# First chunk split in halves, one norm tile on VectorE, every second chunk's sums on GpSimd, and new orders

## The diff under test

Three edits of the work, and new lists:

1. The last of chunk 0's four tiles is normed by DVE (stage last tile), right behind rest norm; ACT's rest does two tiles instead of three.
2. Tiles 2 and 3 of chunk 0 are turned into the bank quad[:, 3] (lead) instead of ps_t, when odd.0 has read that bank. xh and xl of chunk 0 are made in two halves of 256 columns (on DVE first half and turn.0), and up.0.0 multiplies them one after the other, three matmuls of 256 columns each.
3. For chunks 1, 3, 5 and 7 of attention z sums is done by POOL, as three additions (columns 0 to 3 of each head with 4 to 7, then halves of that, then the last two), in the space of wb, which is free by then.
4. All five lists of ORDER are written anew. Nothing else of a stage changes.

```diff
+FIRST, SECOND = slice(0, TOK // 2), slice(TOK // 2, TOK)
+BY_PAIRS = (1, 3, 5, 7)
...
-        "norm.0 rest.0 first_w1h.0 first_w1h.1 first_w1h.2 turn.0 norm.1 load.0 first_w1h.3 up.0.0 turn.1 up.0.1 "
+        "norm.0 rest.0 first_w1h.0 first_w1h.1 turn.0 norm.1 first_w1h.2 first_w1h.3 up.0.0 turn.1 up.0.1 load.0 "
...
+        z4 = wb[:, 0:2].rearrange("p k (m h d) -> p (k m) h d", m=2, h=HEADS)
+        z2 = wb[:, 2].rearrange("p (n h d) -> p n h d", n=NT, h=HEADS)
...
+                if stage == "z sums":
+                    mine = heads(qk[:, i % 2, :, 0, :])
+                    k = 2 * BY_PAIRS.index(i)
+                    pool.wait_ge(s_exp, 2 * i + 2)
+                    wait(pool, s_ze, i)
...
+                    pool.tensor_tensor(z4, mine[:, :, :, 0:4], mine[:, :, :, 4:8], ALU.add).then_inc(s_pairs, 1)
+                    pool.wait_ge(s_pairs, k + 1)
+                    pool.tensor_tensor(z2, z4[:, :, :, 0:2], z4[:, :, :, 2:4], ALU.add).then_inc(s_pairs, 1)
+                    pool.wait_ge(s_pairs, k + 2)
+                    pool.tensor_tensor(zs[:, 0].rearrange("p (n h) -> p n h", n=NT), z2[:, :, :, 0], z2[:, :, :, 1],
+                                       ALU.add).then_inc(s_zs, 1)
...
-                    for n in range(1, NT):
+                    for n in range(1, NT - 1):
...
-                    act.activation(as_tiles(xh[:, i % XT]), turned(i), ACT.Copy).then_inc(s_hi, 1)
+                    if i == 0:
+                        act.activation(xh[:, 0, FIRST], ps_t[:, FIRST], ACT.Copy).then_inc(f_hi, 1)
+                        act.activation(xh[:, 0, SECOND], lead[:, SECOND], ACT.Copy).then_inc(s_hi, 1)
+                    else:
+                        act.activation(as_tiles(xh[:, i % XT]), turned(i), ACT.Copy).then_inc(s_hi, 1)
...
+                if stage == "last tile":
+                    dve.wait_ge(r_nmr, 1)
+                    dve.tensor_scalar(xn[:, 0, NT - 1], X[:, 0, NT - 1], rstd[:, 0, NT - 1:], nmr[:, 0, NT - 1:],
+                                      ALU.mult, ALU.add).then_inc(r_last, 1)
...
+                if stage == "first half":
+                    dve.wait_ge(f_hi, 1)
+                    dve.tensor_tensor(xl[:, 0, FIRST], ps_t[:, FIRST], xh[:, 0, FIRST].bitcast(F32), ALU.subtract).then_inc(f_lo, 1)
+                if stage == "turn" and i == 0:
+                    dve.wait_ge(s_hi, 1)
+                    dve.tensor_tensor(xl[:, 0, SECOND], lead[:, SECOND], xh[:, 0, SECOND].bitcast(F32), ALU.subtract).then_inc(s_lo, 1)
...
+                        if i == 0 and n == NT // 2:
+                            pe.wait_ge(s_od, 1)
+                        to = lead if i == 0 and n >= NT // 2 else ps_t
+                        ins = pe.transpose(to[:, n * P:(n + 1) * P], xn[:, i % XN, n], ident[:])
...
+                    if f == 0 and j == 0:
+                        pe.wait_ge(s_w1, 1)
+                        for half, lo in ((FIRST, f_lo), (SECOND, s_lo)):
+                            pe.wait_ge(lo, 1)
+                            pe.matmul(ps_h[0][:, half], w1h[:, 0, 0:P], xh[:, 0, half], start=True, stop=False)
+                            pe.matmul(ps_h[0][:, half], w1h[:, 0, 0:P], xl[:, 0, half], start=False, stop=False)
+                            ins = pe.matmul(ps_h[0][:, half], w1l[:, 0, 0:P], xh[:, 0, half], start=False, stop=True)
+                        ins.then_inc(s_u, 1)
+                        continue
```

## What the kernel has to compute

```python
x = x + 0.5 * ffn(layernorm(x))
x = x + attn(layernorm(x))
x = x + 0.5 * ffn(layernorm(x))

def attn(x):                              # 16 heads of 8 features
    q, k, v = heads(x @ Wq.T + bq), heads(x @ Wk.T + bk), heads(x @ Wv.T + bv)
    q_prime, k_prime = feature_map(q), feature_map(k)   # exp(x R - 0.5 |x|^2), x / sqrt(8)
    kv = einsum('bhnd,bhne->bhde', k_prime, v)
    z = 1.0 / (sum(q_prime, axis=-1) + 1e-08)
    return einsum('bhnd,bhde,bhn->bhne', q_prime, kv, z) @ Wo.T + bo

def ffn(x):                               # hidden size 512
    # m1, m2: for each batch, products of 4 even and 4 odd token rows
    h = gelu(x @ W1.T + scale * x @ m1.T + b1)
    return h @ W2.T + scale * h @ m2.T + b2
```

## The kernel as it stood

| | us |
|---|---|
| median of 3 runs | 168.94 (168.44 to 169.96) |
| profiled execution, its own time | 168.41 |
| span of the profiled execution, first to last instruction | 166.7 |

### One profiled run, no edit

One profiled execution on the slowest core, in us unless ns is written; L12 is line 12 of the kernel. 1 busy time (PEld: TensorE's weight loads), 2 busy tenths in 40 slices (PEclk: granted clock), 3 DMA queues, 4 the chain that ended last, 5 costly groups with the idle time before them and its releaser, 6 DMA issues.

```text
span 166.7 us, 3400 instructions
## 1 busy us (share of the span) xinstructions
PE 156.5 (94%) x1036; PEld 139.1 (83%) x1036; DVE 125.6 (75%) x418; ACT 124.1 (74%) x249; POOL 91.3 (55%) x126
## 2 busy tenths in 40 slices
PE   6868999999999999899999998699999999999994
PEld 6835998999899889588898976588999989989993
DVE  1799895999489627999999999999997952582112
ACT  3399997687797999467999768899978564774330
POOL 5646648018999979968986892036513299000000
PEclk9999999999999999999999999999999999999999
DMA  4990445371213343322133124434346253255204
GB/s 101 325 292 16 128 129 189 127 193 64 64 65 110 83 148 107 122 67 65 42 110 104 67 65 126 159 95 130 139 117 203 91 152 97 95 152 167 63 0 126
DMA packets 31425, 19.55 MB, mean 117 GB/s; under 512 B 2624, under 2 KB 28464, under 8 KB 31408
## 3 DMA queue, kind: packets, MB, share of 16 engines
q1 hardware_dynamic: 30976, 19.27, 38.6%
q10 hardware_dynamic: 432, 0.07, 0.2%
HBM read 11.94 MB, written 7.40 MB: 116 GB/s over the span
## 4 chain that ended last, share of the span: by engine, by line
PE 83%; ACT 6%; DVE 4%; DMA 2%; issue 2%; SPq 1%; DVEq 0%; ACTq 0%
PE quad L811 33%; PE quad L792 9%; PE quad L793 8%; PE quad L794 8%; PE ps_g L846 4%; PE quad L828 4%; PE ps_t L865 4%; PE quad L830 3%; PE quad L829 3%; DMA X<-in_x_dram 2%; ACT xn L488 2%; PE ps_r L835 2%; ACT gl L528 1%; DVE ex L713 1%; ACT xn L493 1%
## 5 line engine op out<-in xcount | busy, mean ns | idle before, releaser
L811 PEld LDWEIGHTS quad<-w2e,gl 128*128 128x128 f32 x496 | 60.3, 192 | 2.7
L811 PE MATMUL quad<-w2e,gl 128*128 128x128 f32 x496 | 60.6, 275 | 0.0
L528 ACT ACTIVATE gl<-quad,cols 128x512 f32<-128x512 f32 x64 | 42.9, 685 | 15.2 <-PE quad L794 14.9
L792 PE MATMUL quad<-xh,w1h 128*128 128x512 f32 x64 | 28.6, 447 | 2.2 <-DVE xl L631 1.5
L488 ACT ACTIVATE xn<-X,nmr,rstd 128x128 f32<-128x128 f32 x61 | 25.1, 487 | 2.4 <-DVE nmr L603 2.4
L793 PE MATMUL quad<-xl,w1h 128*128 128x512 f32 x64 | 25.3, 395 | 0.0
L794 PE MATMUL quad<-xh,w1l 128*128 128x512 f32 x64 | 25.2, 394 | 0.0
L699 DVE TENSOR_TENSOR X<-quad,X 128x512 f32<-128x512 f32 (+1 forms) x16 | 10.6, 671 | 17.2 <-PE quad L811 16.0
L440 POOL TENSOR_TENSOR X<-X,b2h 128x512 f32<-128x512 f32 x16 | 21.5, 1368 | 0.2 <-DVE X L732 0.2
L413 POOL TENSOR_SCALAR veps<-mv 128x4 f32<-128x4 f32 (+1 forms) x16 | 4.8, 302 | 26.4 <-DVE mv L131 26.4
L415 POOL TENSOR_TENSOR rstd<-veps,mhalf 128x4 f32<-128x4 f32 (+1 forms) x16 | 16.4, 1027 | 1.3
(11 more groups left out here) (109 smaller groups left out, 280.7 us busy)
## 6 DMA issues: line engine op xcount, KB each, us to landing
ev<-token_rows SPq DMA_DIRECT2D x7, 512.0 KB, 3.8
folded<-tq SPq DMA_DIRECT2D x12, 256.0 KB, 2.0
land<-folded SPq DMA_DIRECT2D x48, 64.0 KB, 2.0
folded<-atq SPq DMA_DIRECT2D x8, 256.0 KB, 2.0
aland<-folded SPq DMA_DIRECT2D x32, 64.0 KB, 2.0
X<-in_x_dram SPq DMA_DIRECT2D x7, 256.0 KB, 6.5
out_dram<-X SPq DMA_DIRECT2D x7, 256.0 KB, 2.7
w1t<-in_w1t_dram SPq DMA_DIRECT2D x1, 256.0 KB, 3.5
```

The costliest lines, as they stand in the source:

```text
L528: act.activation(gl[:, f % 2, j], ps_h[j % 2], ACT.Gelu, bias=cols[:, j:j + 1]).then_inc(s_gelu, 1)
L792: pe.matmul(ps_h[j % 2], w1h[:, w, blk], xh[:, f % XT], start=True, stop=False)
L811: ins = pe.matmul(y[:, n * P:(n + 1) * P], gl[:, f % 2, j, n * P:(n + 1) * P], w2e[:, f // PER_B % 2, j], start=(j == 0), stop=(j == HB - 1))
```

## Measured

The edit saved 0.82% of the run time.

| | before | after |
|---|---|---|
| median, us (12 runs each, taken together) | 169.53 (168.16 to 170.5) | 167.53 (167.14 to 168.84) |
| ratio after to before | | 0.9918, 95% interval 0.989 to 0.9945 |
| profiled execution, us | 168.41 | 167.53 |
| its span, us | 166.7 | 165.8 |

The kernel became 0.8% faster; forecast was 1.8%. The time lies within the range (164.3 to 168.7), but the gain falls short of the 1% that the prediction called a change. Between the two profiled executions the difference is 0.88 us, where the sum gave 3.0. (The two medians alone would give a ratio of 0.988; the kernel before varies, and in four later groups of runs its median lay between 168.87 and 169.81.)

The account below looks back on a forecast made before the run. TensorE's work plus its waits were taken as the bound, with PE following DVE in attention. Head 0.6, attention 2.3, tail 0.1 sum to 3.0 us off 168.41: 165.4, or 165.9 on the median's scale; range 164.3 to 168.7.

Parts of the forecast that it names:

- the sum: Whole kernel: head 0.6, attention 2.3 and tail 0.1 make 3.0 us off the profiled run's 168.41.
- The first ffn: 17 to 66 us: PE has no waits before and none after the change; gain 0.
- The rival of the ports: POOL and DVE block each other at w1l.4 and first_w1l.3: gain 1.2 if DVE is second at both; chance 0.22.
- The head: Up to 17 us: PE 0.6 us ahead, the split itself giving 0.15, the rest coming from ACT's order.
- caught up by up.0.3: Head: up.0.1 starts 0.25 later, its w1l being behind stats.3, but this is made up by up.0.3.
- Attention: 70 to 108 us: DVE loses 2.5 us of work ahead of feat.7.1; gain 2.3, up.8.0 at about 105.1.
- inside the sum, since DVE sets the pace: Attention: o.2 on PE stands earlier and newly waits 0.9 for mo, counted as no further loss.
- the relief doesn't reach PE: Attention: another chain (mo, qturn, land) is as long as DVE's; gain only some 1.2, 167.7 us; chance 0.11.
- POOL as the bound: Attention: POOL sets the pace from 3.2 us a chunk, slower from about 4.8; chance 0.07, including an unseen wait that size.
- The tail: From up.8.0 on: turn.9 is ready as PE arrives at up.9.0, a gain of 0.1.

Follow-up runs that it names:

- e1: The changed kernel with down.1.3 on PE moved from between up.2.1 and up.2.2 to ahead of up.3.0; ratio to the kernel before 0.9892.
- e7: The changed kernel with split_weights.0 and down.1.3 on PE put back where the kernel before had them; ratio to the kernel before 0.9943.
- e2: The changed kernel with bias.2 to bias.5 earlier in POOL's list; ratio to the kernel before 0.9919.
- e8: e5 with POOL's order changed: bias.8, bias.9 and abias.7 behind z.5, aturn.7 ahead of z_sums.5; ratio to the kernel before 1.0312.
- e12: e8 with bias.8, bias.9 and abias.7 moved on POOL from behind z.5 to behind stats.11; ratio to the kernel before 1.0248.
- e6: The kernel before in its old orders, with only the split into halves and the last tile's norm on DVE; ratio to the kernel before 1.0028.
- e11: e3 with feat.6.0 ahead of head_sums.6.1 on DVE and o.2 behind qk.6.0 on PE; ratio to the kernel before 0.9951.
- e13: e3 with one move, feat.6.0 ahead of head_sums.6.1 on DVE; ratio to the kernel before 0.9875.
- e5: The kernel before in its own orders, with only z_sums of chunks 1, 3, 5, 7 moved to POOL's three adds; ratio to the kernel before 1.0179.
- e4: The changed kernel with z_sums of chunks 1, 3, 5, 7 back on DVE; ratio to the kernel before 1.0004.
- e3: The kernel before up to attention, the changed lists from there, sums on POOL, no split, no last tile; ratio to the kernel before 0.9904.

## Looking back

### Why the prediction was wrong

Of the 3.0 us of the sum 0.9 came out: the first ffn fell short by 1.0, attention by 0.6, head and tail by 0.25 each.

**The first ffn: "From 17 to 66 us PE has no waits before, and the walk finds none after."** This step failed, for 1.0 us. Two things were missed. PE's list has up.2.2, up.2.3, up.3.0, up.3.1 with nothing between, where an up block waits for the gelu of two blocks earlier: ACT's gelu takes 0.68, PE's block 0.70, and the way from one to the other isn't free. e1 shows the same 0.4 at another place where three such blocks meet, and in e7, which keeps them apart, it is gone. And w1l.2 had a margin of 0.6, the least in this stretch but for w1l.1's 0.3; the block took 0.78. The walk asked of every transfer whether it was in time, and let each instruction have the length of its row.

**The rival of the ports** had the right mechanism at the wrong place. At the two places that the prediction named nothing was lost: w1l.4 went first at 105.18 (0.68), and bias.8 behind it took 1.75, for which nobody waited; first_w1l.3 took 0.28.

```profile
105.18 0.68 DVE L709 TENSOR_TENSOR w1l<-w1r,w1h 128x512 fp32r<-128x512 f32 x1
...
105.25 3.02 POOL L446 TENSOR_TENSOR X<-X,b2h 128x512 f32<-128x512 f32 x2
```

The margin was 0.07 us. It is 0.06 to 0.07 in all nine traces that have these lists for attention, so it holds; but the prediction's working had the two within 0.05 us of each other and could not tell which comes first. The block was met at w1l.2 and turn.5, and e2, e8 and e12 show what it costs with more instructions on both sides: in e8 4.19 us instead of 1.1. The Trainium skill (SBUF — State Buffer, Who interferes with whom) has it that whoever issues first holds the port for its whole length, and that a DVE instruction with at most one SBUF input, outside the modes that use two ports, isn't touched. The traces agree: in after feat.7.0 and feat.7.1, which read PSUM and one SBUF tensor, take 1.28 us together while bias.8 runs.

**The head: 0.6, measured 0.35.** first half came at 9.98 (forecast 9.8), up.0.3 at 13.82 (13.5), up.1.0 at 14.92 (14.6). Of each, 0.10 is not the change's: chunk 1's load landed that much later than in the trace of before (stats.1 at 6.30 and 6.20). The term that failed is that up.0.1 is 0.25 later and "caught up by up.0.3". It came at 11.99 instead of 11.57, right behind first_w1l.1, and was not caught up: gelu 0.1 on ACT waited for it, starting 0.66 behind turn.1 instead of 0.47, and up.0.3 for the gelu. In before, turn.1 and gelu 0.1:

```profile
12.32 0.58 ACT L502 ACTIVATE xh<-ps_t 128x512 fp32r<-128x512 f32 x1
12.79 0.68 ACT L528 ACTIVATE gl<-quad,cols 128x512 f32<-128x512 f32 x1
```

In after, with first_w1l.1 and up.0.1; above them the last tile and norm.1:

```profile
7.35 0.34 DVE L636 TENSOR_SCALAR xn<-X,rstd,nmr 128x128 f32<-128x128 f32 x1
...
9.81 1.65 ACT L508 ACTIVATE xn<-X,nmr,rstd 128x128 f32<-128x128 f32 x4 [0.40 <-DVE nmr L627]
...
11.66 0.27 DVE L706 TENSOR_TENSOR w1l<-w1r,w1h 128x128 fp32r<-128x128 f32 x1
...
11.99 0.50 PE L843 MATMUL quad<-xh,w1h 128*128 128x512 f32 x1
...
12.33 0.58 ACT L526 ACTIVATE xh<-ps_t 128x512 fp32r<-128x512 f32 x1
12.99 0.69 ACT L552 ACTIVATE gl<-quad,cols 128x512 f32<-128x512 f32 x1
```

norm.1 on ACT was to start at 9.65 and started at 9.81, the landing's 0.10 and 0.06 more, after 0.40 of idle. The last tile took 0.34 on DVE (forecast 0.22, bounds 0.2 to 0.5) and stands ahead of DVE's own norm.1, for which ACT waits. What ACT was spared, 0.38 (0.88 for the tiles of rest instead of 1.26), it waited. That the split gives little while DVE is full was right, and e6 shows it alone.

**Attention: 2.3, measured 1.7.** DVE's terms were right: 2.5 us of work less. The three adds took 1.57 to 1.60 us in the stage (forecast 1.75), gram.6 no longer waited. up.8.0 was forecast at 105.1 and started at 106.97, 1.3 of it late at the stage's entry, 0.6 within. Within, PE did not follow DVE any more: feat.7.0 ended at 106.47 and w1l.4 at 105.86, and PE came at 106.97 through its own waits:

```profile
92.81 1.16 PE L916 MATMUL ps_t<-mo,qt 128*128 128x128 f32 x8 [0.59 <-ACT mo L579]
...
98.93 0.47 PE L879 MATMUL quad<-wah,xah 128*128 128x512 f32 x1 [0.38 <-DVE ex L748]
...
103.35 1.13 PE L916 MATMUL ps_t<-mo,qt 128*128 128x128 f32 x8 [0.18 <-issue]
106.97 0.48 PE L843 MATMUL quad<-xh,w1h 128*128 128x512 f32 x1
```

o.2's wait had been seen and put down as lying "inside the sum, since DVE sets the pace". That was the rival "the relief doesn't reach PE", in part; that in e11 and e13 a wait taken away at one place comes back at the next fits two chains of about equal length.

**POOL as the bound** was priced by POOL's busy time: from 3.2 us a chunk on. e5 shows it slower at 1.58 a chunk, with POOL busy for 29.76 of 41.00 us. What counts is what stands behind the adds in the queue, and the change's new orders were no accompaniment but half of the change; which of the five lists it takes is not shown, only that POOL's alone, as in e8 and e12, is not enough. The forecast itself, which walked the new orders, had this right. (By its own sum the kernel would have been slower from 4.4 us a chunk on, not 4.8: 25.7 + 3 x 4.4 is the stretch's 38.3 and the head's 0.6.)

**The tail** lost 0.15 to short waits at up.9.0 and up.9.2, where 0.1 was to be gained.

The landing of chunk 1's load alone moved by 0.7 us between these runs (stats.1 at 6.05 to 6.79). Counted from it, the head is steady: up.1.0 starts 8.61 to 8.62 us behind stats.1 in after, e1, e2, e4 and e7, which have the change's head, and 9.52 to 9.54 in before, e3, e5, e11 and e13, which have the old one. So at an equal landing the head is worth 0.45. In e8 and e12, with the old head too, it is 9.74 and 10.09: there PE's matmuls of lead and select went on starting 0.21 us apart up to 7.7 and 7.9 us, instead of 0.11 from 6.4 us or earlier, and turn.0 stands behind them in that list; after, where it stands between the two selects, lost nothing by that, with 0.21 up to 7.75 us. What stays open is how much of this the medians hold.

### What to carry to other kernels

Work moved to an engine with idle time is priced by what stands behind it in that engine's queue, not by the engine's busy time: here the same adds, 1.6 us a chunk, made the kernel 1.8% slower in the old order and 0.8% faster in the new. When an order changes, list the instructions by margin, and ask of those with the least margin what could stretch them; and look for runs of GpSimd instructions beside VectorE instructions with two SBUF inputs. A wait that is removed counts as gain only when the next chain has been walked too.

### What was not expected of the hardware

The block adds up: four VectorE instructions of 0.3 us against three GpSimd instructions of 1.3 in a row took as long as all three together (e8). The row for w1's line in e8 (minimum, median and maximum in ns, over 28 instructions) has the longest of them:

```profile
L675 DVE SCALAR_TENSOR_TENSOR w1r<-ev,od,w1t x28: 307/346/1391, 19.9 to 152.4; 128x128 f32<-128x128 f32 x28
```

1.39 us is one GpSimd instruction and a little: w1.4's first three took 1.34 to 1.39 each, the fourth, with GpSimd through, 0.34. GpSimd's own three took 1.28 to 1.31, as where nothing meets them. Behind one 128x512 instruction of VectorE they took 1.74 (bias.5 in after) and 1.75 (bias.8).

TensorE's clock fell behind the long waits. Busy time by stretch of e8, then of e12 (the number before the DMA share is the granted clock):

```profile
105.40:111.00 5.60, 1.66 (x14) 1.38 (x12) 5.60 (x10) 2.86 (x8) 4.03 (x4) 0.91 0.12 47
111.00:117.00 6.00, 5.88 (x22) 5.30 (x23) 5.63 (x19) 4.88 (x8) 1.64 (x3) 0.51 0.50 133
117.00:165.00 48.00, 48.00 (x335) 43.93 (x334) 28.98 (x87) 32.24 (x62) 17.98 (x20) 1.00 0.41 122
```
```profile
114.00:116.40 2.40, 0.45 (x3) 0.21 (x2) 2.40 (x5) 0.95 (x2) 1.71 (x3) 1.00 0.72 218
116.40:119.00 2.60, 2.52 (x8) 2.03 (x9) 2.42 (x13) 2.46 (x6) 2.04 (x3) 0.62 0.03 6
```

After 4.06 us of waiting TensorE ran at 0.51, the lower level of 1.2 GHz, until about 117 us; from up.8.0 to up.9.0 it took 6.6 us instead of 5.0. After 2.04 us in e12 the clock was 0.62 for a stretch. Waits of up to 1.58 us by starts left it at 1.00 in the profiled execution of before; in other executions of that kernel the clock fell, as the section on the result tells.
